# Scaling gathered rows in place, two blocks ahead, in the relational sweeps of a four-layer graph network

**Trace summary.** One profiled execution on the slowest core, in us unless ns is written; L12 is line 12 of the kernel. 1 busy time (PEld: TensorE's weight loads), 2 busy tenths in 40 slices (PEclk: granted clock), 3 DMA queues, 4 the chain that ended last, 5 costly groups with the idle time before them and its releaser, 6 DMA issues. The chain is left out here.

```text
span 6674.8 us, 93840 instructions
## 1 busy us (share of the span) xinstructions
PE 4703.3 (70%) x25732; PEld 2386.7 (36%) x25732; DVE 4144.2 (62%) x5449; ACT 1050.9 (16%) x2570; POOL 4156.6 (62%) x4319
## 2 busy tenths in 40 slices
PE   4686585777775767765767674667777364999996
PEld 2343242444443334333333342222222252333332
DVE  6888875677755666654666662444444686666665
ACT  0000001000012222222222221111111121222221
POOL 5566544777747756536756533777777136777776
PEclk9888786888867888886888885555555585555555
DMA  5454241444425444424544433545454393444443
GB/s 113 112 153 116 80 107 44 86 87 92 84 66 108 104 96 102 94 61 102 107 98 98 96 73 100 127 115 131 127 130 128 81 303 90 111 111 111 110 111 86
DMA packets 813392, 709.50 MB, mean 106 GB/s; under 512 B 327091, under 2 KB 708038, under 8 KB 809036
## 3 DMA queue, kind: packets, MB, share of 16 engines
q1 hardware_dynamic: 370760, 307.07, 17.7%
q0 software_dynamic: 163392, 179.39, 15.7%
q10 hardware_dynamic: 279092, 221.24, 10.2%
HBM read 458.15 MB, written 248.73 MB: 106 GB/s over the span
## 5 line engine op out<-in xcount | busy, mean ns | idle before, releaser
L1010 POOL DMA_INDIRECT G<-tab_d,idx x2368 | 2295.9, 970 | 1342.0 <-issue 767.7
L1102 DVE TENSOR_SCALAR work<-ps,node_no 125x1024 bf16<-125x1024 int16 x2700 | 1816.6, 740 | 791.1 <-PE ps L1029 788.6
L716 POOL DMA_INDIRECT G<-tab_d,idx x1616 | 1544.0, 955 | 520.3 <-issue 488.6
L1029 PE MATMUL ps<-work,PB 125*64 125x512 bf16 x11250 | 1328.0, 400 | 0.0
L1029 PEld LDWEIGHTS ps<-work,PB 125*64 125x64 bf16 x11250 | 649.9, 116 | 666.9 <-issue 142.8
L1163 ACT ACTIVATE O<-ps 128x512 f32<-128x512 f32 x404 | 241.3, 597 | 3020.8 <-PE ps L1065 2958.9
L813 DVE TENSOR_TENSOR work<-ps,work 76x512 f32<-76x512 f32 (+1 forms) x404 | 276.6, 685 | 624.0 <-PE ps L740 583.6
L1133 DVE TENSOR_TENSOR_SCAN run<-hold,run,ps 128x512 f32<-128x512 bf16 x404 | 513.6, 1271 | 234.0 <-PE ps L1039 198.7
L740 PE MATMUL ps<-ident,G 128*76 128x128 f32 (+1 forms) x1616 | 417.0, 413 | 330.8 <-DMA G<-tab_d,idx 256.2
L1065 PE MATMUL ps<-ident,run 128*128 128x128 f32 x1616 | 355.7, 357 | 406.6 <-DVE run L1133 397.5
L1029 PE MATMUL ps<-work,node_tiles 125*64 125x512 bf16 x4950 | 596.7, 407 | 0.0
(11 more groups left out here) (282 smaller groups left out, 3406.5 us busy)
## 6 DMA issues: line engine op xcount, KB each, us to landing
scan_d<-O ACTq DMA_DIRECT2D x505, 256.0 KB
G<-tab_d,idx POOLq DMA_INDIRECT x3984
work<-spread_d SPq DMA_DIRECT2D x404, 152.0 KB
hold<-hold_d SPq DMA_DIRECT2D x404, 128.0 KB
PC<-norm_d SPq DMA_DIRECT2D x68, 512.0 KB
spread_d<-PC ACTq DMA_DIRECT2D x28, 1152.0 KB
msg_d<-G ACTq DMA_DIRECT2D x202, 128.0 KB, 2.3
G<-msg_d SPq DMA_DIRECT2D x101, 256.0 KB, 7.6
```

Of the source, the lines that this page charges most:

```text
L716: g.indirect_dma_start(G[:, u, c, 0:width], None, table, bass.IndirectOffsetOnAxis(ap=idx[:, u // GRP, q:q + 1], axis=0)).then_inc(gathere ...
L1010: g.indirect_dma_start(GP[:, slot(u), c, h, :], None, table, bass.IndirectOffsetOnAxis(ap=idx[:, u // 2 % 3, q:q + 1], axis=0)).then_inc(g ...
L1029: last = pe.matmul(bank[h * D:(h + 1) * D, :], pieces[:, c * CHUNK + k, t, :], onehot[:, c % OHR, k, h * BLK:(h + 1) * BLK], start=c + k + ...
L1102: ins = v.tensor_scalar(onehot[:, c % OHR, k, :], src_ps.bitcast(I16), node_no[0:NP, n:n + 1], None, ALU.is_equal)
```

**Old kernel.**

| | before |
| --- | --- |
| median of the runs | 6679.32 us |
| the profiled execution | 6676.5 us, span 6674.8 us |
| PE busy | 4703.3 us, 70% |
| DVE busy | 4144.2 us, 62% |
| POOL busy | 4156.6 us, 62% |
| ACT busy | 1050.9 us, 16% |
| scaling activations (L1152) | x1216, 331/332/350 ns, from 2026.8 to 4009.7 us |
| transposes of gathered rows that were scaled (L1054) | x608, median 421 ns |
| window 2400 to 2700 us: PE, DVE, ACT, POOL busy | 215.64, 196.11, 67.52, 181.41 us of 300 |
| PE clock granted in that window | 0.86 of full speed |

**Task.**

```python
def rgcn_conv(x, W, root, b, src, dst, etype):          # R = 4 kinds of edge
    H = jnp.einsum('nd,rde->rne', x, W)
    msg = H[etype, src]                                 # a gathered row of 64 per edge
    seg = etype * N_NODES + dst
    deg = segment_sum(ones, seg, R * N_NODES)
    norm = jnp.where(deg > 0, 1.0 / jnp.maximum(deg, 1.0), 0.0)
    msg = msg * norm[seg][:, None]                      # one scale per edge
    agg = segment_sum(msg, dst, N_NODES)
    return agg + x @ root + b

h = jax.nn.relu(rgcn_conv(x, W1, root1, b1, src, dst, etype))
out = rgcn_conv(h, W2, root2, b2, src, dst, etype)
```

**Change tried.** ScalarE writes the scaled rows over the gathered ones in their ring slot, and TensorE transposes from that slot. The scaling runs two blocks ahead of the block that is copied out where it ran one ahead; before the first body it does blocks 0 and 1, ahead of the split. ScalarE no longer waits for a transpose before it scales, and a slot is given back to the gathers by its transpose where its scaling gave it back.

```diff
@@ -1002,8 +1002,7 @@
                             gated(g, s, landed(s, i, u, 6, 16, per))
                         if is_look(u):
                             return
-                        freed = scaled if scale else turned_
-                        gated(g, freed, through(freed, i, u + 1 - per, per))
+                        gated(g, turned_, through(turned_, i, u + 1 - per, per))
                         for c in range(CPB):
                             for h in range(2):
                                 q = (u % 2 * 2 + h) * CPB + c
@@ -1049,9 +1048,8 @@
                             s = gathered[slot(u)]
                             wait_for(pe, s, landed(s, i, u, per, full, per))
                         gated(pe, scanned, through(scanned, i, u - 1, per))
-                        src = GS2[:, u % 2] if scale else GP[:, slot(u)]
                         for c in range(CPB):
-                            last = pe.transpose(ps[u % 2][:, c:BLK:CPB], src[:, c, :, :].rearrange("p h f -> p (h f)"), ident[:, :])
+                            last = pe.transpose(ps[u % 2][:, c:BLK:CPB], GP[:, slot(u), c].rearrange("p h f -> p (h f)"), ident[:, :])
                         last.then_inc(turned_, 1)
 
                     def body(i, u, left):
@@ -1146,18 +1144,21 @@
                     def scale_rows(i, u):
                         s = gathered[slot(u)]
                         wait_for(a, s, landed(s, i, u, per, full, per))
-                        wait_for(a, turned_, through(turned_, i, u - 1, per))
                         for c in range(CPB):
                             for h in range(2):
-                                ins = a.activation(GS2[:, u % 2, c, h, :], GP[:, slot(u), c, h, :], ACT.Copy,
+                                ins = a.activation(GP[:, slot(u), c, h, :], GP[:, slot(u), c, h, :], ACT.Copy,
                                                    scale=scal[:, bass.ds(i * (per * CPB) + (u + h * HALF) * CPB + c, 1)])
                         ins.then_inc(scaled, 1)
 
+                    def scale_next(i, u):
+                        if is_look(u):
+                            a.sem_inc(scaled, 1)
+                        else:
+                            scale_rows(i + u // per, u % per)
+
                     def body(i, u, left):
-                        if scale and left and is_look(u + 1):
-                            a.sem_inc(scaled, 1)
-                        elif scale and left:
-                            scale_rows(i, u + 1)
+                        if scale and left > 1:
+                            scale_next(i, u + 2)
                         wait_for(a, backt, through(backt, i, u + 1, per))
                         wait_for(a, stored[u % 3], landed(stored[u % 3], i, u - 3, 3, 16, per))
                         a.activation(O[:, u % 3], ps[6 + u % 2][:, :].rearrange("p (c h f) -> p h c f", h=2, f=D), ACT.Copy
@@ -1165,7 +1166,8 @@
                         gated(a, copied, through(copied, i, u + 1, per))
                         a.dma_start(scan2[i * per + u], O[:, u % 3]).then_inc(stored[u % 3], 16)
                     if scale:
-                        scale_rows(0, 0)
+                        scale_next(0, 0)
+                        scale_next(0, 1)
                     if look is not None:
                         for n in range(3):
                             if n:
```

**Effect.** Run time stayed within half a per cent, up by 0.21%.

The changed kernel takes 6693.07 us (median of 20 runs, 6685.64 to 6699.8) against 6678.67 us before (20 runs, 6674.42 to 6685.4): the ratio is 1.0021, with a 95% interval of 1.0014 to 1.0027. It is 14.4 us slower, where 65 us less was forecast (6612 us, range 6555 to 6640). The profiled execution took 6692.09 us (6676.5 us before).

The account below looks back on a forecast made before the run. TensorE's path, held up by ScalarE's loop, was taken to bound the relational sweeps: 50 x 1.7 = 85 us saved, 20 us lost at sweep starts, net 65 us, 6614 us; predicted 6612 us, range 6555 to 6640.

Parts of the forecast that it names:

- the look-up starts earlier because the transpose no longer waits for ScalarE: Relational sweeps, last gathered block: transpose done before, turn back waits only for VectorE's scan, look-up 1.7 us earlier.
- VectorE's loop: Relational sweeps: VectorE goes from scan to one-hots to scan without a pause, and this loop does not move.
- a look-up that starts 1.7 us earlier makes each group 1.7 us shorter: Only the last of three gathered blocks shortens the group; 25 look-ups in each of two sweeps, 85 us saved.
- less waiting would let TensorE keep the full clock into the look-up: Look-up's first matmuls, at half clock before: possible extra gain of up to a microsecond per look-up.
- The late start of each sweep: Block 1's scaling ahead of the table split delays each sweep by 10 us (eight gathers), 20 us lost.
- The way to a slower kernel that the forecast named: Only 0.6 us gained per look-up, 0.7 us more at half clock, plus late starts: about 6704 us; slower 0.03.
- Scaling in place and the later release of the slots: Ring slots: later release costs nothing while gathers run far ahead; the prediction gives no separate term for scaling in place.

**Why the prediction was wrong.**

The forecast was 6612 us with a chance of 0.93 for faster; the kernel took 6693.07 us against 6678.67 us. A sweep has 25 groups: three gathered blocks, then a look-up block. Settled groups are those behind the first ten or so of a sweep, whose lengths repeat.

**The main cause.** TensorE's clock took back what the earlier scaling gave. In three settled groups of the kernel before, the look-up started 4.38, 4.16 and 4.85 us after the start of the last scan ahead of it, 4.46 us on the mean; in the changed kernel it was 2.45, 2.44 and 2.45 us. That is 2.0 us won per look-up. In the same groups the look-up itself grew from 17.66 to 18.10 us and the eight products with the weights behind it from 3.67 to 5.25 us: 0.45 + 1.58 = 2.0 us lost, all of it TensorE at 1.2 GHz where it had 2.4 GHz (granted clock in the products 0.50 against 1.00, mean over settled groups 0.82 against 0.86). Then seven fillers (matmuls into a PSUM bank that nobody reads) were put into the 2.05 us in which TensorE waits for VectorE to sort the looked-up rows by kind, ahead of the products. The products ran at the full clock, and the changed kernel took 6605.5 us. The same fillers left the kernel before at 6678.7 us. So the half clock in the products is the main loss, and the change is worth 73 us when that is kept off.

**That the look-up starts earlier because the transpose no longer waits for ScalarE** was right, and the size too (forecast 1.7 us per look-up, measured 2.0 us in settled groups). VectorE's loop kept its length, as forecast: scans start 4.47 us apart in both kernels.

**That a look-up that starts 1.7 us earlier makes each group 1.7 us shorter** was the step that failed. It took the length of every later TensorE instruction as given. Three settled groups take 112.65 us in the kernel before (look-ups at 2504.19 and 2616.84 us) and 112.64 us in the changed one (2507.65 and 2620.29 us). They also take 112.64 us with the scaling in place but one block ahead, in the kernel before with fillers at the sorting, and in the changed kernel with the split ahead of block 1's scaling. Five kernels in which the stretch from the last scan to the look-up differs by up to 2 us have one length to 0.01 us. They come to it from either side: the first three groups of a sweep took 113.31 us in the kernel before, 112.06 us in the changed kernel with the split first. As soon as all long waits of TensorE were filled with such matmuls and the mean clock was 1.00, the lengths came apart: 103.87 us for the kernel before, 101.63 us for the changed one. That the rhythm of the clock changes sets the common length is what these numbers suggest. No run shows the rule by which it does, and this stays open.

**That less waiting would let TensorE keep the full clock into the look-up** was wrong in its sign. The look-up became slower (17.70 to 18.16 us, mean of 50). In both kernels it begins at a granted clock of 0.50; in one settled group of each this lasted for its first 3.0 us before and 3.6 us after. And a second stretch at half clock appeared in the products, which the forecast left out; the wait of 2.05 us ahead of them did not change. The same wait, after the same dense look-up, goes with 3.67 us in one group and with 5.27 us in another: the changed kernel has one group in its first sweep with 3.67 us, the kernel before one group in each sweep with 5.24 and 5.36 us. So neither the wait nor the matmuls right before it decide alone. What is left is where the group falls against the chip's own timing; that is argued, since no run moved one group by itself. The Trainium skill (TensorE: Matmul & The Clock Gate, "What's actually happening") says that activity is watched in a free-running window that does not follow the kernel. By that rule a small shift of a loop can add or remove a stretch at half clock; these groups agree with it.

**The late start of each sweep** had the right sign and was set too large. Scaling block 1 ahead of the split was forecast to cost 10 us per sweep, from eight gather issues of 1.24 us. It cost 4.7 us (30.2 us from the first scaling to the first look-up, 25.45 us before). The issues do take that long: the last one of block 0 starts at 2018.37 us in the changed kernel, the last one of block 1 at 2028.36 us. But block 0's rows are there only 6.9 us after that, at 2025.26 us, and block 1's 2.5 us after, at 2030.87 us, so the two blocks land 5.61 us apart. With the split moved back ahead of that scaling, the changed kernel took 6678.2 us, level with the kernel before.

**How the 14.4 us come about.** Per sweep, the start is 4.7 us longer; first to last look-up 1.1 and 1.3 us longer (902.76 and 902.65 us against 901.67 and 901.38 us); the end, from the last look-up to the issue of the sweep's last store, 1.7 and 1.8 us longer (30.36 us in both against 28.63 and 28.60 us), with products at half clock in it. That is about 7.5 us per sweep, 15 us in all. The gain of 2.0 us per look-up, some 100 us, appears in no part of it.

**Part of the forecast gain was itself the half clock.** The 1.7 us were read off a transpose of 1.09 us and a turn back of 1.06 us, both at 1.2 GHz. With all long waits filled, these take about 0.65 us, ScalarE's loop ends only a little behind VectorE's, and the change is worth 0.75 us per group. The kernels took 6536.05 us before and 6512.31 us after: 23.7 us, with the later starts of the sweeps taken off.

**The way to a slower kernel that the forecast named**, a gain of only 0.6 us per look-up and 0.7 us more at half clock in the look-up, was not the one taken. The gain was 2.0 us, the look-up lost 0.45 us, and the 1.58 us in the products stood in no term. It had the clock as the danger, at too low a price and in the wrong place.

**Scaling in place and the later release of the slots** were forecast to be free. With scaling in place but one block ahead, the kernel took 6679.7 us, and the stretch from the last scan to the look-up was no longer than before (4.34, 3.93 and 4.69 us against 4.38, 4.16 and 4.85 us), so they are.

**What to carry to other kernels.**

Where TensorE waits in a loop and the trace shows its granted clock between the two levels, a shorter path is not yet a shorter loop: compare the loop's length over several turns, and the duration of one and the same matmul group, before and after, before a gain is booked. If the length does not move when the path does, fill TensorE's waits with matmuls that serve nothing, in both kernels. Here it levelled the clock, told what the change is worth, and was itself worth far more (142 us) than the change. And what is moved ahead of a loop goes ahead of everything else in that engine's order: put it behind work that others wait for.

**What was not expected of the hardware.**

- Fillers made the kernel before 2.1% faster (6536.05 us against 6678.27 us) while TensorE did more: its look-up of 150 matmuls fell from 17.70 to 16.38 us. The Trainium skill (TensorE: Matmul & The Clock Gate, "What's actually happening") puts the penalty of ramping up below 1% of a typical kernel's span; here, where the clock falls and rises again in every group, the measurement says more.
- The same eight products took 3.67 us or about 5.3 us after the same 2.05 us of waiting, and one state or the other held for dozens of groups in a row.
- Three groups took 112.64 or 112.65 us in five kernels. With the fillers ahead of the products alone, the changed kernel took 215.04 us for six, in a pattern that alternates between about 35.3 and 36.4 us per group. In the two kernels with a granted clock of 1.00 the length was another for each, 103.87 and 101.63 us.
